# Positions added by TensorE, tokens copied by ScalarE, no Newton step behind the reciprocal root, and other small moves in the scan of a vision tower

### What does this kernel compute?

```python
h = einsum('bnd,de->bne', patches, W) + b + pos_emb          # tokens

A = -exp(A_log)                                               # 192 channels x 16 states
bc = x @ W_bc;  B_sel, C_sel = bc[..., :16], bc[..., 16:]
delta = softplus(x @ W_dt @ W_dtp + b_dt)
delta = delta * rsqrt(mean(delta * delta, -1) + 1e-06) * rms_scale
delta = center + half_range * tanh((delta - center) / half_range)
half = 0.5 * delta[..., None] * A
A_bar = (1 + half) / (1 - half)
B_bar = sqrt(delta)[..., None] * B_sel[:, :, None, :] / (1 - half)
Bx = B_bar * (0.5 * (x + x_prev))[..., None]                  # x_prev: zero at each image's start
h_t = A_bar * h_(t-1) + Bx                                    # scan over the 36 patches of an image
y = sum(C_sel[:, :, None, :] * h, -1) + D_param * x
h = layernorm(h + y)
```

### What does the change do?

The position of each token becomes two more products on TensorE (identity times pos, added into the same bank behind the six of the embedding), and the bank is then copied to xt by ScalarE (octet 1 by VectorE) instead of being added to pos by VectorE. The three VectorE instructions that refined rs by one Newton step go; rs is what ScalarE's Exp of -0.5 times the logarithm gives. The product of dl with rs is one instruction, moved from the end of step 2 to behind the scan of step 3, and the factor rms_scale moves into the scale of Tanh, which becomes two instructions. The spread of u for the fourth step of the next octet goes from behind that octet's C product to ahead of the last state sum of the present one. v, ch and the products that spread u and sum the states leave out the separator columns (36 of 37).

```diff
@@ embed (TensorE)
                     if i == KC and after:
-                        pe.wait_ge(s_rms, x * 5 - 3)
-                    mm = nc.tensor.matmul(bank(7 - half, 128, W), w_tok_sb[:, c, half * 128:half * 128 + 128],
-                                          patch_sb[:, par, c, :], start=(c == 0), stop=(c == KC - 1))
+                        pe.wait_ge(s_msact, x * 2 - 1)
+                    nc.tensor.matmul(bank(7 - half, 128, W), w_tok_sb[:, c, half * 128:half * 128 + 128],
+                                     patch_sb[:, par, c, :], start=(c == 0), stop=False)
                     if c == KC - 1:
-                        mm.then_inc(s_emb, 1)
+                        if not after and half == 0:
+                            pe.wait_ge(s_id, 16)
+                            pe.wait_ge(s_setup, 1)
+                        nc.tensor.matmul(images(bank(7 - half, 128, W)), id_sb[:, :],
+                                         pos_sb[:, half, :].unsqueeze(1).to_broadcast([128, OCT, SLOT]), start=False,
+                                         stop=True).then_inc(s_emb, 1)
@@ spread_u (TensorE)
-                    mm = nc.tensor.matmul(bank(i, 128, W), spread[rows, q, :], u[rows, par, k * W:(k + 1) * W],
+                    mm = nc.tensor.matmul(images(bank(i, 128, W))[:, :, 1:], spread[rows, q, :],
+                                          images(u[rows, par, k * W:(k + 1) * W])[:, :, 1:],
                                           start=True, stop=True, tile_position=(r * 32, 0))
@@ add_states (TensorE)
-                    mm = nc.tensor.matmul(psum[r * 32:r * 32 + 32, b, 0:W], gather[:, q, :], ch[:, m % 2, i, :],
+                    mm = nc.tensor.matmul(images(psum[r * 32:r * 32 + 32, b, 0:W])[:, :, 1:], gather[:, q, :],
+                                          images(ch[:, m % 2, i, :])[:, :, 1:],
@@ octet (TensorE)
-                    if m + AHEAD < STEPS or next_states:
+                    if m and (m + AHEAD < STEPS or next_states):
                         pe.wait_ge(s_v, o * STEPS + m + AHEAD)
...
+                if next_states:
+                    pe.wait_ge(s_v, (o + 1) * STEPS + AHEAD)
+                    spread_u(1 - par, AHEAD)
                 add_states(o, par, STEPS - 1)
@@ ahead of the first octet (TensorE)
-            for m in range(1, AHEAD):
+            for m in range(1, AHEAD + 1):
                 pe.wait_ge(s_v, m)
                 spread_u(0, m)
@@ ScalarE
+            def tokens(x, par, k):
+                act.wait_ge(s_emb, x * 2 + k + 1)
+                fn(xt[:, par, k, :], psum[:, 7 - k, 0:W], ACT.Copy, s_xt)
...
-                    act.wait_ge(s_rms, x * 5 + 5)
-                    fn(zr[:, :, :], dl[:, :, :], ACT.Tanh, s_tanh, scale=1.0 / HALF, bias=clamp_bias[:, 0:1])
-                    act.wait_ge(s_tanh, x + 1)
+                    act.wait_ge(s_rms, x + 1)
+                    for k in range(2):
+                        fn(zr[:, k, :], dl[:, k, :], ACT.Tanh, s_tanh, scale=rms_scale[:, k:k + 1],
+                           bias=clamp_bias[:, 0:1])
+                    act.wait_ge(s_tanh, x * 2 + 2)
...
+            TOKENS_AT = {5: 0, 6: 1}    # in ScalarE's octet, ahead of that step's decays; octet 0 behind the setup
@@ VectorE
-            def tokens(x, par, k):
-
-                dve.wait_ge(s_emb, x * 2 + k + 1)
-                V.tensor_tensor(images(xt[:, par, k, :]), images(psum[:, 7 - k, 0:W]),
-                                pos_sb[:, k, :].unsqueeze(1).to_broadcast([128, OCT, SLOT]), ALU.add).then_inc(s_xt, 1)
...
                     dve.wait_ge(s_msact, x * 2 + 2)
-                    V.scalar_tensor_tensor(out=rt[:, :], in0=rs[:, :], scalar=-0.5 / D, in1=rs[:, :],
-                                           op0=ALU.mult, op1=ALU.mult).then_inc(s_rms, 1)
-                    dve.wait_ge(s_rms, x * 5 + 1)
-                    V.scalar_tensor_tensor(out=rt[:, :], in0=psum[:, 6, 0:W], scalar=1e-6 * D, in1=rt[:, :],
-                                           op0=ALU.add, op1=ALU.mult).then_inc(s_rms, 1)
-                if part == 4:
-                    dve.wait_ge(s_rms, x * 5 + 2)
-                    V.scalar_tensor_tensor(out=rs[:, :], in0=rt[:, :], scalar=1.5, in1=rs[:, :],
-                                           op0=ALU.add, op1=ALU.mult).then_inc(s_rms, 1)
-                    dve.wait_ge(s_rms, x * 5 + 3)
-                    for k in range(2):
-                        V.scalar_tensor_tensor(out=dl[:, k, :], in0=dl[:, k, :],
-                                               scalar=vec[:, V_RMS + k:V_RMS + k + 1], in1=rs[:, :],
-                                               op0=ALU.mult, op1=ALU.mult).then_inc(s_rms, 1)
+                    V.tensor_tensor(dl[:, :, :], dl[:, :, :], rs[:, :].unsqueeze(1).to_broadcast([128, 2, W]),
+                                    ALU.mult).then_inc(s_rms, 1)
...
-                V.tensor_tensor(w3(v[:, m % 2, 0:3 * W]), psum[:, 0:3, 0:W],
-                                b_rows[:, par, 0:W].unsqueeze(1).to_broadcast([128, 3, W]), ALU.mult).then_inc(s_v, 1)
+                V.tensor_tensor(tokens_of(v[:, m % 2, 0:3 * W]),
+                                psum[:, 0:3, 0:W].rearrange("p i (n s) -> p i n s", s=SLOT)[:, :, :, 1:],
+                                images(b_rows[:, par, 0:W])[:, :, 1:].unsqueeze(1)
+                                .to_broadcast([128, 3, OCT, PATCHES]), ALU.mult).then_inc(s_v, 1)
@@ octet (VectorE)
                     V.tensor_tensor_scan(f3(h[:, :, :]), f3(abar[:, m % AB]), vsum[:, m % 2], 0.0,
                                          ALU.mult, ALU.add).then_inc(s_h, 1)
+                    if next_states and m == 3:
+                        states(o + 1, 1 - par, 6)
...
-                    V.tensor_tensor(ch[:, m % 2], h[:, :, :], psum[:, 3, 0:W].unsqueeze(1).to_broadcast([128, 3, W]),
-                                    ALU.mult).then_inc(s_ch, 1)
+                    V.tensor_tensor(tokens_of(f3(ch[:, m % 2])), tokens_of(f3(h[:, :, :])),
+                                    images(psum[:, 3, 0:W])[:, :, 1:].unsqueeze(1)
+                                    .to_broadcast([128, 3, OCT, PATCHES]), ALU.mult).then_inc(s_ch, 1)
...
-                    if next_tokens and m in TOKENS_AT:
-                        tokens(o + 2, par, TOKENS_AT[m])
-            STATES_AT = {1: (1,), 2: (6, 4)}
+            STATES_AT = {1: (1,)}
```

More of the change, by code:

```diff
@@ L103, in vit_tower @@
         clamp_bias = sb("clamp_bias", [128, 1])
+        rms_scale = sb("rms_scale", [128, 2])
         idle = sb("idle", [1, 16])
@@ L201, in vit_tower @@
         s_w0, s_w3 = sem("token_first_in"), sem("token_weights_in")
+        s_id = sem("identity_in")
         s_w1, s_w2, s_patch = sem("weights1_in"), sem("weights2_in"), [sem("patch_in0"), sem("patch_in1")]
@@ L237, in vit_tower @@
         block = ctx.enter_context(nc.Block())
-        N_CONSTS, N_W1, N_W2 = 3, 5, 3
+        N_CONSTS, N_W1, N_W2 = 3, 4, 3
         @block.sync
@@ L445, in _ @@
             pe.wait_ge(s_w1, 16 * N_W1)
-            pe.wait_ge(s_setup, 1)
             for half, p in ((0, 128), (1, D1)):
@@ L674, in split_weights, with octet @@
                 fn(rest_hi[:, :, :], raw_rest[:, :, :], ACT.Identity, s_whi, scale=vec[0:D1 + 2, V_BIAS:V_BIAS + 1])
-            def octet(o, par, next_states, splits={}):
+            def octet(o, par, next_states, next_tokens, splits={}):
                 for m in range(STEPS):
+                    if next_tokens and m in TOKENS_AT:
+                        tokens(o + 2, par, TOKENS_AT[m])
                     if next_states:
@@ L698, in _ @@
                 act.dma_start(dst[:], src).then_inc(s_consts, 16)
-            for dst, src in ((w_dt_sb, w_dt), (w_dtp_sb, w_dtp), (id_sb, ident), (w_bc_in, w_bc),
-                             (pair_sb, pair_ident)):
+            act.dma_start(id_sb[:], ident).then_inc(s_id, 16)
+            for dst, src in ((w_dt_sb, w_dt), (w_dtp_sb, w_dtp), (w_bc_in, w_bc), (pair_sb, pair_ident)):
                 act.dma_start(dst[:], src).then_inc(s_w1, 16)
@@ L704, in _ @@
             act.wait_ge(s_setup, 1)
+            for k in range(2):
+                tokens(0, 0, k)
             for part in (0, 1, 2, 4):
@@ L713, in _ @@
                 for par in range(2):
-                    octet(o2 * 2 + par, par, True)
-            octet(OCTS - 2, 0, True, {4: 0})
-            octet(OCTS - 1, 1, False, {3: 1})
+                    octet(o2 * 2 + par, par, True, True)
+            octet(OCTS - 2, 0, True, False, {4: 0})
+            octet(OCTS - 1, 1, False, False, {3: 1})
             def stage_batch(j):
@@ L902, in _ @@
             V.memset(u[:, :, 2 * W:], 0.0)
-            V.memset(v[:, :, 3 * W:], 0.0)
+            for k in range(2):
+                V.memset(v[:, k, ::SLOT], 0.0)
             V.memset(b_rows[:, :, W:], 0.0)
@@ L916, in _ @@
             dve.wait_ge(s_consts, 16 * N_CONSTS)
+            V.tensor_scalar(rms_scale[:, :], vec[:, V_RMS:V_RMS + 2], 1.0 / HALF, None, ALU.mult)
```

(44 more changed lines are left out.)

### What did one profiled run look like?

How to read it: one execution, slowest core, us unless ns; L and a number is a source line. 1 busy time by engine, 2 the same in 40 slices (tenths; PEclk the granted TensorE clock), 3 DMA queues, 4 the chain that set the end, 5 groups by cost and what they waited for, 6 DMA issues and landing times.

```text
span 618.1 us, 8609 instructions
## 1 busy us (share of the span) xinstructions
PE 494.9 (80%) x2595; PEld 343.8 (56%) x2595; DVE 500.9 (81%) x937; ACT 292.2 (47%) x536; POOL 182.4 (30%) x193
## 2 busy tenths in 40 slices
PE   7777877777888867786466366969999999999995
PEld 5533333333434423342122033669999999999994
DVE  2457999999999999999989848487777777787783
ACT  1557476565764657646762132423334343343341
POOL 0022453434434344343555641101111111110100
PEclk9887789998789899889567555979999999999998
DMA  6144380823708246093462130000000000000000
GB/s 200 52 119 132 96 215 14 223 75 101 208 12 226 71 97 153 13 211 124 105 147 97 37 103 0 1 1 7 6 13 6 6 13 6 6 13 6 12 8 13
DMA packets 17448, 45.56 MB, mean 74 GB/s; under 512 B 2801, under 2 KB 6993, under 8 KB 17431
## 3 DMA queue, kind: packets, MB, share of 16 engines
q1 hardware_dynamic: 16503, 45.03, 27.5%
q10 hardware_dynamic: 928, 0.33, 0.2%
HBM read 41.76 MB, written 3.59 MB: 73 GB/s over the span
## 4 chain that ended last, share of the span: by engine, by line
PE 49%; DVE 19%; issue 15%; ACT 6%; DMA 5%; POOL 3%; SPq 1%; DVEq 1%; POOLq 0%; ACTq 0%
PE psum L549 22%; PE psum L577 6%; DVE ch L992 6%; DVE h L982 4%; DVE v L964 3%; PE psum L328 3%; DMA abar<-lnd_rows 3%; PE psum L360 2%; PE psum L560 2%; PE psum L400 2%; ACT L609 2%; DMA raw_rest<-in_w_rest_dram 1%; ACT ze L609 1%; DMA patch_sb<-in_patches_dram 1%; PE psum L521 1%
## 5 line engine op out<-in xcount | busy, mean ns | idle before, releaser
L794 POOL TENSOR_TENSOR vsum<-v 128x888 f32<-128x888 f32 x63 | 105.0, 1667 | 184.2 <-DVE h L982 159.6
L982 DVE TENSOR_TENSOR_SCAN h<-abar,vsum 128x888 f32<-128x888 f32 x64 | 135.5, 2117 | 3.7
L609 ACT ACTIVATE abar<-abar,decay_bias 128x288 f32<-128x288 f32 x186 | 85.6, 526 | 64.8 <-DMA abar<-lnd_rows 64.8
L360 PE MATMUL psum<-u,spread 32*128 32x296 f32 x384 | 54.9, 504 | 52.3 <-DVE v L964 49.1
L964 DVE TENSOR_TENSOR v<-psum,b_rows 128x888 f32<-128x888 f32 x64 | 67.9, 1060 | 8.8 <-PE psum L360 8.8
L609 ACT ACTIVATE h<-psum 128x576 f32<-128x576 f32 x54 | 35.2, 651 | 77.7 <-PE psum L549 77.7
L360 PEld LDWEIGHTS psum<-u,spread 32*128 32x128 f32 x384 | 21.6, 201 | 85.9 <-DVE v L964 75.6
L400 PE MATMUL psum<-ch,gather 128*32 128x296 f32 x384 | 51.5, 482 | 21.2 <-DVE ch L992 21.2
L992 DVE TENSOR_TENSOR ch<-h,psum 128x888 f32<-128x888 f32 x64 | 68.3, 1068 | 0.1
L328 PE MATMUL psum<-patch_sb,w_tok_sb 128*128 128x296 f32 x192 | 64.8, 472 | 0.7 <-DMA patch_sb<-in_patches_dram 0.7
L1185 DVE TENSOR_TENSOR prod<-psum,h 128x576 f32<-128x576 f32 x54 | 40.9, 758 | 20.0 <-ACT h L609 20.0
(11 more groups left out here) (199 smaller groups left out, 851.1 us busy)
## 6 DMA issues: line engine op xcount, KB each, us to landing
abar<-lnd_rows SPq DMA_DIRECT2D x62, 444.0 KB, 8.2
patch_sb<-in_patches_dram SPq DMA_DIRECT2D x7, 888.0 KB, 10.9
lnd_rows<-lnd SPq DMA_DIRECT2D x48, 37.0 KB
raw_low<-in_w_low_dram SPq DMA_DIRECT2D x3, 576.0 KB
raw_tail<-in_w_tail_dram SPq DMA_DIRECT2D x3, 576.0 KB
out_dram<-ot SPq DMA_DIRECT2D x18, 96.0 KB, 1.6
raw_rest<-in_w_rest_dram SPq DMA_DIRECT2D x3, 297.0 KB
patch_sb<-in_patches_dram SPq DMA_DIRECT2D x2, 444.0 KB, 5.6
```

The source lines that it names most:

```text
L360: mm = nc.tensor.matmul(bank(i, 128, W), spread[rows, q, :], u[rows, par, k * W:(k + 1) * W], start=True, stop=True, tile_position=(r * 32 ...
L609: i = nc.scalar.activation(out, in_, f, **kw)
L794: nc.gpsimd.tensor_tensor(vsum[:, m % 2], v[:, m % 2, 0:3 * W], v[:, m % 2, 1:3 * W + 1], ALU.add).then_inc(s_vs, 1)
L982: V.tensor_tensor_scan(f3(h[:, :, :]), f3(abar[:, m % AB]), vsum[:, m % 2], 0.0, ALU.mult, ALU.add).then_inc(s_h, 1)
```

### What were the times without the change?

| what | value |
|---|---|
| time, median of 3 runs | 620.59 us (620.42 to 621.18) |
| the profiled execution's own time | 619.89 us |
| span in the profile | 618.1 us |
| VectorE (DVE) busy | 500.9 us, 81% |
| TensorE matmul (PE) busy | 494.9 us, 80% |
| ScalarE (ACT) busy | 292.2 us, 47% |
| GpSimd (POOL) busy | 182.4 us, 30% |
| VectorE busy from 140 to 200 us | 57.82 of 60 us |
| TensorE busy from 140 to 200 us | 49.02 of 60 us |
| ScalarE busy from 140 to 200 us | 35.75 of 60 us |

### What was expected?

VectorE, hardly idle in the eight scan octets, was taken as the bound: 4.2 us less 0.8 leaves 3.4 a full octet; six give 20.4, octet 6 3, octet 7 0.3, together 23.7 us off, to 597 us (590 to 604).

### Faster or slower?

Change in run time: -2.6%.

The changed kernel took 604.87 us (median of 4 runs, 603.64 to 605.89) against 620.73 us of the kernel before (620.42 to 621.18). The ratio is 0.9743, 95% interval 0.9718 to 0.9768: 15.9 us faster. The forecast was 597 us, 590 to 604, so the sign was right and the size was not: two thirds of the 23.7 us that were expected came. Two of the four executions took 603.6 and 603.9 us and two 605.8 and 605.9; the profiled one is of the slower two: 605.82 us, with a span of 603.7 us.

A forecast was written before the change was run, and what follows sets the result against it.

The forecast's parts named there:

- VectorE sets the time of the scan stage: Eight octets of scan steps: VectorE is hardly idle, so an instruction removed shortens the end, unless another engine cannot follow.
- Newton step, one dl product for two, no wait for rs: Per octet on VectorE: three Newton instructions 1.4 us, one dl product fewer 0.25 us, wait for rs 0.5 us.
- Shorter v and ch: Per octet on VectorE: 864 elements written instead of 888 saves 0.4 us in sixteen instructions.
- The rival of the prediction: Scan steps: strided v and ch run row by row, 0.3 us more each, 38 us, making 635 us; slower 0.03.
- Two token sums: Six octets: VectorE loses the two token sums, saving 0.9 us per octet.
- Spread of u ahead of the last state sum: Octet's boundary: VectorE's wait for the spread of u ends with the earlier spread, 0.7 us each.
- A give-back of 0.8 us: Per octet: ScalarE's slack used up, its preparation late; VectorE waits 0.8 us at dl's sum and the spread of u.
- No change at the start: First octet's start: gains the Newton step but waits for the positions' products, 0 us.

### Why was the prediction too large?

The change was to take 23.7 us off and took 15.9. Most of what came off is the Newton step, the second dl product and the wait for rs: 2.1 us in a steady octet. The main cause of the shortfall: the product of dl (the step size) with rs (the reciprocal root), which was moved behind the scan of step 3 to hide its wait for rs, makes GpSimd's product for the next octet (u) start 1.6 us later against the scans than with that product ahead of the scan, by way of ScalarE's Tanh, logarithm and Exp that stand between the two. GpSimd's sum for step 6 (vsum) then meets the scan of step 5 and is held until that scan ends (3.37 us instead of 1.67), and VectorE's next v, which reuses the buffer that this sum reads, waits 1.5 us, in seven octets 10.6 us. With that one product put back ahead of the scan the kernel took 600.04 us instead of 604.87, although the wait for rs came back with 7.0 us in all; every sum took 1667 ns again and the wait for vsum was gone. With four buffers of v instead of two it took 598.83 us.

In the scan stage, where all of the 23.7 us were to come off, the profiles show 12.6: 9.7 of 20.4 in octets 0 to 5, 1.5 of 3 in octet 6, and 1.4 instead of 0.3 in octet 7, where the wait for the spread of u shrank too. Ahead of the first scan 1.3 us were added, and behind the last scan 3.0 came off, which no term had and no run ties to the change. So the total came nearer to the forecast than its working did, by luck.

Point by point, for a steady octet:

- *VectorE sets the time of the scan stage, so its instructions come off the end.* Right: an octet is a chain of VectorE's instructions before and after, and it became shorter by what VectorE lost less its new waits.
- *Newton step, one dl product for two, no wait for rs: 2.15 us.* Right in size: the two steps concerned went from 10.95 to 8.78 us, of which 0.1 is the shorter v and ch. But the move that ended the wait for rs is the one that cost the wait for vsum.
- *Shorter v and ch: 0.4 us.* Right: 4.10 to 4.05 us in a step with nothing else, eight times. The rival of the prediction, that the strided form runs row by row and costs 0.3 us more each, fell with 1037 ns for v (1059 before) and 1043 for ch (1067); no run shows the 0.3 us.
- *Two token sums: 0.9 us.* Mis-sized, 0.3 us. The prediction took their busy time, 454 ns each. They stood between ch, the product with C, and a scan that must wait for the end of ch anyway. With positions and tokens alone moved off VectorE the two steps became 0.16 and 0.15 us shorter in most octets, waits elsewhere grew by as much, and the kernel took 620.21 us, the time of before (619.98 beside it). By the steady octets that is 0.6 us times six, 3.6 us of the shortfall.
- *Spread of u ahead of the last state sum: 0.7 us.* The wait went, but the scan of step 1 came forward into GpSimd's sum of the tokens and took 2.54 us instead of 2.0. With the spread alone put back, a steady octet took 0.1 to 0.2 us more, the last octet 1.2, and the kernel 607.39 us, 2.5 more.
- *A give-back of 0.8 us, by ScalarE's preparation coming late.* This step failed: it named the wrong engine and made the loss too small. ScalarE's slack was not used up: its wait for VectorE at the sum of dl went from 3.37 to 1.96 us, and VectorE waited for that preparation 0.7 us in all, once. The reading under it was loose too: the decays that were to end just before the octet does ended at 160.94 us, 0.4 us after the next octet's first scan had begun. The give-back was 2.1 us an octet: 0.55 in step 1 and 1.5 in step 5, both by GpSimd, for which the prediction had no term; it was busy for 30% of the span.
- *No change at the start.* The first scan came 1.3 us later in the profile of the change, but at 42.2 to 42.7 us in the experiments with the same or a similar start (42.22 before). It is not shown to belong to the change.

The sum by what was measured: 2.1 + 0.4 + 0.3 + 0.7 less 2.1 gives 1.4 us an octet, and the steady octets went from 38.45 to 37.07 us. The forecast had 4.2 less 0.8.

In these traces the collision goes by who starts first. The scans that one of GpSimd's instructions made longer (u, vsum or the sum of tokens, before the change and in every run) ended 1.86 to 1.87 us after that instruction's end, where a scan alone takes 2.00 us: they got next to nothing done until then. An instruction of GpSimd that starts in the middle of a scan gets about 0.2 us of work done until the scan ends: vsum ends 1.46 us after it and needs 1.67 alone, u 1.24 us after it and needs 1.44. GpSimd's recorded ends can be relied on here: the v that waits starts 0.03 us after the end of vsum in octets 0 to 5. Beside v and ch, which read one of their operands from PSUM, the same sum takes 1667 ns.

A second kind of VectorE instruction shows the same. The product of dl with rs has both inputs in SBUF, and in its new place it meets the sum of step 4 in seven octets, which then takes 2.05 to 2.11 us. Nothing is lost by it here, since that sum ends at 137.83 and the scan of step 4, behind ch, starts only at 138.37:

```profile
135.56 0.75 DVE L959 TENSOR_TENSOR dl<-dl,rs 128x592 f32<-128x592 f32 x1
```

```profile
135.72 2.11 POOL L816 TENSOR_TENSOR vsum<-v 128x888 f32<-128x888 f32 x1 [2.38 <-DVE h L990]
```

The Trainium skill, "SBUF — State Buffer", section "Who interferes with whom", states that a VectorE instruction with two inputs in SBUF contends with a GpSimd instruction that reads SBUF, and its section "Summary: rules for kernel authors" that of such two the second to issue fully blocks until the first finishes. The trace agrees: the scan reads abar and vsum from SBUF and vsum<-v was held to 3.37 us, while v and ch have one input in PSUM and left the sums at 1.67 us.

What stays open: the time between the last scan and the end, in code that is the same, was 270.8 us in the profile before and 267.7 to 269.2 in the others. No run shows why. Collisions are left in octets 0 to 6 in every one of these runs: with the product put back the scans of steps 1 and 5 still took 2.54 and 2.68 us.

### What carries over to other kernels?

An engine that is far from busy can still decide what a shorter chain brings: ask which of its instructions will run beside which of the bottleneck's once the order shifts, and which buffer waits for them. Moving an instruction behind a long one to hide its wait also delays all that depends on it: here the product behind a scan of 2.0 us made u 1.6 us later. An instruction between two others that wait on each other can cost less than its busy time (0.17 us of 454 ns here), so what removing it brings is read from the distance between its neighbours and not from its row.

### What did the runs show that was not expected?

A scan on VectorE and an elementwise instruction on GpSimd that do not wait for each other's data still take turns: 63 sums at 1667 ns became a mean of 1904 with the longest at 3367, and scans of 2.00 us took 2.54 us in step 1 and up to 2.91 with four buffers of v, with the same instructions. The trace before the change showed it already, in the scan of step 5 of octets 0 to 6 (2.63 us) and in u (2.26 us instead of 1.44). Taking a wait away left over half of the cost in place where its cause was such a collision: four buffers of v took 1.6 us off one step and 0.9 us appeared in the next.
